# GpSimd prepares the next batch's context keys one tile at a time over four units, not two tiles at once

**Profiler page.** How to read it: one execution, slowest core, us unless ns; L and a number is a source line. 1 busy time by engine, 2 the same in 40 slices (tenths; PEclk the granted TensorE clock), 3 DMA queues, 4 the chain that set the end, 5 groups by cost and what they waited for, 6 DMA issues and landing times.

```text
span 812.5 us, 12057 instructions
## 1 busy us (share of the span) xinstructions
PE 738.4 (91%) x3764; PEld 581.2 (72%) x3764; DVE 573.1 (71%) x1111; ACT 438.1 (54%) x840; POOL 311.0 (38%) x368
## 2 busy tenths in 40 slices
PE   3956758999899998999989999899999999999997
PEld 3624347777667776678776777777888888888886
DVE  4979565679856788577896887776666666566665
ACT  2678444766657666566675665544434343333332
POOL 4135645459745687456874666300000000000000
PEclk9969868999999999999999999999999999999999
DMA  7800000000000000000001000125333333333321
GB/s 265 335 0 2 13 1 1 1 1 2 1 14 0 0 0 0 13 0 0 0 0 39 1 1 1 40 69 162 94 121 114 121 96 116 117 118 101 107 80 53
DMA packets 24942, 44.65 MB, mean 55 GB/s; under 512 B 2704, under 2 KB 9680, under 8 KB 24656
## 3 DMA queue, kind: packets, MB, share of 16 engines
q1 hardware_dynamic: 23376, 43.72, 16.6%
q10 hardware_dynamic: 1536, 0.56, 0.3%
HBM read 43.09 MB, written 1.18 MB: 54 GB/s over the span
## 4 chain that ended last, share of the span: by engine, by line
PE 66%; DVE 21%; ACT 5%; issue 5%; DMA 1%; DVEq 0%; SPq 0%; ACTq 0%
PE ps L892 14%; PE ps L894 13%; PE ps L893 13%; PE ps L1083 4%; PE ps L1085 4%; PE ps L1084 4%; DVE nmx L1629 3%; PE ps L1212 3%; PE ps L1142 3%; PE ps L1154 3%; DVE paT_lo L1545 3%; PE ps L1188 2%; DVE qf L1708 1%; DMA X<-in_x 1%; ACT pa L729 1%
## 5 line engine op out<-in xcount | busy, mean ns | idle before, releaser
L892 PE MATMUL ps<-lnT_hi,W_hi 128*128 128x512 f32 x272 | 106.0, 390 | 0.0
L562 POOL TENSOR_TENSOR pa<-pa,rin 128x384 f32<-128x384 f32 (+1 forms) x64 | 61.0, 953 | 117.6 <-DVE rin L1647 117.5
L893 PE MATMUL ps<-lnT_lo,W_hi 128*128 128x512 f32 x272 | 105.8, 389 | 0.0
L894 PE MATMUL ps<-lnT_hi,W_lo 128*128 128x512 f32 x272 | 105.8, 389 | 0.0
L836 ACT ACTIVATE aT_hi<-aT 128x512 fp32r<-128x512 f32 x68 | 43.0, 632 | 109.5 <-DVE aT L1572 109.4
L723 ACT ACTIVATE paT_hi<-ps 128x512 fp32r<-128x512 f32 x112 | 62.9, 597 | 67.6 <-PE ps L1212 67.4
L729 ACT ACTIVATE pa<-ps,nbq,qsc 128x384 f32<-128x384 f32 (+1 forms) x128 | 91.9, 730 | 5.7 <-DVE nbq L1636 5.7
L1545 DVE TENSOR_TENSOR paT_lo<-ps,paT_hi 128x512 fp32r<-128x512 f32 x112 | 73.3, 680 | 18.1 <-ACT paT_hi L723 18.1
L1545 DVE TENSOR_TENSOR aT_lo<-aT,aT_hi 128x512 fp32r<-128x512 f32 x68 | 47.1, 693 | 47.2 <-ACT aT_hi L836 47.2
L1831 DVE TENSOR_TENSOR hT<-hT,cb 128x512 f32<-128x512 f32 x64 | 44.3, 692 | 41.1 <-ACT hT L830 38.2
L1212 PE MATMUL ps<-identf,pa 128*128 128x128 f32 x448 | 62.8, 277 | 10.9 <-DVE paT_lo L1545 10.4
(11 more groups left out here) (259 smaller groups left out, 1853.6 us busy)
## 6 DMA issues: line engine op xcount, KB each, us to landing
cb<-c_rows SPq DMA_DIRECT2D x64, 256.0 KB, 3.5
kst<-in_experts SPq DMA_DIRECT2D x34, 384.0 KB, 3.0
wq_raw<-in_wq SPq DMA_DIRECT2D x1, 2048.0 KB, 13.0
wo_raw<-in_wo SPq DMA_DIRECT2D x1, 2048.0 KB, 19.4
X<-in_x SPq DMA_DIRECT2D x4, 256.0 KB, 4.7
ctxT<-in_ctxT_in SPq DMA_DIRECT2D x1, 1024.0 KB, 11.8
ctx_sb<-in_ctx_in SPq DMA_DIRECT2D x1, 1024.0 KB, 13.7
out_dram<-X SPq DMA_DIRECT2D x4, 256.0 KB, 2.5
```

Source lines behind the costliest of these rows:

```text
L562: nc.gpsimd.tensor_tensor(pa[:, s, i, 0:n], pa[:, s, i, 0:n], rin[:, s, i:i + 1].to_broadcast([P, n]), ALU.mult).then_inc(pn_done, 1)
L892: mm(out, lhs[0], rhs[0], start=start, stop=False)
L893: mm(out, lhs[0], rhs[1], start=False, stop=False)
L894: return mm(out, lhs[1], rhs[0], start=False, stop=stop)
```

**Old kernel.**

| what | before |
|---|---|
| time, median of 3 runs | 813.84 us (813.52 to 814.15) |
| profiled execution, its own time | 814.27 us |
| its span | 812.5 us |
| TensorE busy | 738.4 us (91%) |
| VectorE busy | 573.1 us (71%) |
| ScalarE busy | 438.1 us (54%) |
| GpSimd busy | 311.0 us (38%) |
| GpSimd idle ahead of `pa` (L562, 64 instructions) | 117.6 us, of it 117.5 until VectorE's `rin` |
| stretch 208 to 311 us, one batch of attention | TensorE 97.74, VectorE 77.91, GpSimd 67.01 us busy |

**Task.**

```python
def rms_norm(x, w, eps=EPS):
    var = jnp.mean(jnp.square(x), axis=-1, keepdims=True)
    return x * jax.lax.rsqrt(var + eps) * w
...
k_ctx = (h_ctx_kv @ wk_ctx).reshape(B, T, NUM_KV_HEADS, HEAD_DIM)
k_ctx = rms_norm(k_ctx, k_norm_w)
...
k_full = jnp.concatenate([k_ctx, k], axis=1)
...
scores = jnp.einsum('blhd,bmhd->bhlm', q, k_full) * scale + mask
probs = jax.nn.softmax(scores, axis=-1)
```

**Modification.** Per batch change, before: in unit 5 one multiply, one add and one power make 16 scales, and in unit 6 two operations over 128x1024 elements scale and weight both context tiles. After: the scales of tiles 0 and 1 (8 columns) are made in unit 3, tile 0 is scaled and weighted in unit 4, the scales of tiles 2 and 3 are made in unit 5, tile 1 is scaled and weighted in unit 6. The two operations are over 128x512 elements each. Each piece has the same place in its unit as before: behind the query products and ahead of `qsc`. The chain of semaphore values is counted anew.

```diff
--- before.py
+++ after.py
@@ -531,22 +531,32 @@
                     if j == UB - 3 and not old:
                         pool.wait_ge(k_ssq, 4)
                         key_scales(2, 4).then_inc(krs_ready, 1)
-                    if j == UB - 3 and new and old:
-
+                    if new and old:
                         bn = b + 1
-                        pool.wait_ge(k_ssq, 4 * bn + 4)
-                        link(nc.gpsimd.tensor_tensor(kve[:, :], kss[:, :, :].rearrange("p c g -> p (c g)"),
-                                                     numbers[:, 2:3].to_broadcast([P, 16]), ALU.mult), kve_ready, 2 * bn - 1)
-                        link(nc.gpsimd.tensor_tensor(kve[:, :], kve[:, :], numbers[:, 3:4].to_broadcast([P, 16]), ALU.add),
-                             kve_ready, 2 * bn)
-                        nc.gpsimd.tensor_tensor(krs[:, :], kve[:, :], minus_half[:, :], ALU.pow).then_inc(krs_ready, 1)
-                    if j == UB - 2 and new and old:
-                        bn = b + 1
-                        pool.wait_ge(krs_ready, bn + 1)
-                        k4 = kst[:, 0:2, :].rearrange("p c (g d) -> p (c g) d", d=DH)
-                        link(nc.gpsimd.tensor_tensor(k4, k4, krs[:, 0:2 * NG].unsqueeze(2).to_broadcast([P, 2 * NG, DH]), ALU.mult),
-                             kc_normed, bn)
-                        nc.gpsimd.tensor_tensor(k4, k4, bc(nw[:, 1, :], 2 * NG), ALU.mult).then_inc(kf_ctx, 1)
+
+                        def scales(lo, hi, n):
+                            part, m = slice(lo * NG, hi * NG), (hi - lo) * NG
+                            pool.wait_ge(k_ssq, 4 * bn + hi)
+                            link(nc.gpsimd.tensor_tensor(kve[:, part], kss[:, lo:hi, :].rearrange("p c g -> p (c g)"),
+                                                         numbers[:, 2:3].to_broadcast([P, m]), ALU.mult), kve_ready, n)
+                            link(nc.gpsimd.tensor_tensor(kve[:, part], kve[:, part], numbers[:, 3:4].to_broadcast([P, m]), ALU.add),
+                                 kve_ready, n + 1)
+                            return nc.gpsimd.tensor_tensor(krs[:, part], kve[:, part], minus_half[:, 0:m], ALU.pow)
+
+                        def norm_ctx(i, n):
+                            k = heads(kst[:, i, :])
+                            link(nc.gpsimd.tensor_tensor(k, k, krs[:, i * NG:(i + 1) * NG].unsqueeze(2).to_broadcast([P, NG, DH]), ALU.mult),
+                                 kc_normed, n)
+                            return nc.gpsimd.tensor_tensor(k, k, bc(nw[:, 1, :], NG), ALU.mult)
+
+                        if j == 3:
+                            link(scales(0, 2, 4 * bn - 3), kc_normed, 3 * bn - 2)
+                        elif j == 4:
+                            norm_ctx(0, 3 * bn - 1)
+                        elif j == 5:
+                            scales(2, 4, 4 * bn - 1).then_inc(krs_ready, 1)
+                        elif j == 6:
+                            norm_ctx(1, 3 * bn).then_inc(kf_ctx, 1)
                     if j + 2 < UB and old or j + 2 >= UB and new:
                         pool.wait_ge(qss_done, u + 3)
                         link(nc.gpsimd.tensor_tensor(qve[:, s2, :], qss[:, s2, :], numbers[:, 1:2].to_broadcast([P, REP]), ALU.add), qve_ready, u + 3)
```

**Outcome.** The edit cost 1.1% of the run time.

The kernel became slower: 823.49 us (median of 4, 822.77 to 824.46) against 813.90 us before, a ratio of 1.0114 with a 95% interval of 1.0098 to 1.0131. That is 9.6 us more, 3.2 us for each of the three batch changes.

A forecast was written before the change was run, and what follows sets the result against it. The prediction took VectorE's chain, not GpSimd's share, to set the time at a batch change. About 0.5 us net gained at each of three changes made 1.5 us, from 813.84 to 812.3 us, range 810.6 to 814.5.

The forecast's parts named there:

- the shorter power in unit 5: Unit 5: power 1.04 us shorter, so GpSimd's scaling of probabilities might start first and hold VectorE's own-key work, 0.5 us.
- the sum: Over the three batch changes: 3 x 0.5 = 1.5 us gained, from 813.84 to 812.3 us.
- a hold in unit 4: Unit 4 at each batch change: tile 0's weighting on GpSimd might hold VectorE's qf, 0.5 us.
- the way to slower: Holds in units 5 and 4, 1.0 us per change, 0.5 net of the gain: 815.3 us; slower by over 0.2%: chance 0.17.
- unit 6: Unit 6 at batch changes: nbq about 1.2 us less, qf held some 0.6 us more, net about 0.5 us gained each.
- the work added in units 3 and 4: Units 3 and 4: about 2.3 us more GpSimd work each, counted as nothing because GpSimd idles 117.6 us ahead of the probabilities.

**Why the prediction was wrong.**

I predicted 812.3 us with a range of 810.6 to 814.5; the measured time is 823.49 us.

- **The main cause.** The change takes a 16-column power of 2.91 us out of unit 5 and puts one of 1.65 us in its place (a unit is one group of four query heads on 128 rows, units 5 and 6 are `j == 5` and `j == 6` in the diff). GpSimd then comes to the scaling of the probabilities 0.22 us ahead of VectorE's sum on the own keys (those made from the rows themselves); before, it was 0.14 us behind. Both read tiles in SBUF, the on-chip memory, and the one that began second took longer, by about what the first still had to run. GpSimd stays ahead of its old place for the rest of the unit, so VectorE's sum takes 1.16 us (before 0.67), its scaling 1.73 (1.20), its product by the cosines 1.21 (0.68), a product by the sines 1.04 (0.41), and `nbq`, the small bias for the softmax, 1.12 (0.51). VectorE's results reach TensorE late, TensorE stands idle for 3.4 us at each batch change, and its granted clock falls behind that; about two thirds of the 9.6 us are this lower clock. With the short power alone the kernel took 822.00 us; with the change whole but the full power put back it took 813.21 us; with the change whole and GpSimd made to wait for VectorE's sum it took 812.61 us, 0.25% less than the kernel before.

- **The step that failed: the shorter power in unit 5 was put at nothing in the sum.** I saw that GpSimd would start on the probabilities earlier and named it, with a hold in unit 4, only as the way to slower: 0.5 us a change for each, 815.3 us in all, in a case that had a chance of 0.17. It is what happened, at three batch changes out of three, and it cost 3.2 us a change. The trace of the kernel before gave the margin: the two instructions stood 0.14 us apart, and the power is 1.26 us shorter. A shift larger than the margin turns the order, since the reciprocals that GpSimd waits for are ready ahead of VectorE's sum. I had also priced it as one hold, where five instructions of VectorE in units 5 and 6 became longer, by 2.55 us in all when the one that became shorter is counted in.

- **The term that was missing: TensorE's clock.** The sum and the way to slower both left it out. VectorE's delay left TensorE idle for 3.4 us in unit 6, where before it had waited 0.9, 0.7 and 1.0 us with work between. Behind it the granted clock was at its lower level (1.2 GHz) for 13.7 us over the three changes. With TensorE kept busy by matmuls that nobody reads, the clock stayed at 1.00 and the kernel took 817.07 us. So about 6.4 us of the loss are the clock and about 3.3 us the delay itself. The Trainium skill, page "TensorE: Matmul & The Clock Gate", section "HAM oscillation — how this bites in real kernels", describes this pattern: matmul bursts with long waits between them fall back to the lower clock each time. This case's trace agrees, with 0.53 of full speed from 208 to 211 us.

- **What held: unit 6.** I forecast that in unit 6 `nbq` would be free of GpSimd (1.36 us to 0.15), that `qf`, VectorE's sum of the rotated query, would be held instead by about 0.6 us, and 0.5 us gained per change. Where the order in unit 5 was kept, nbq took 0.14 to 0.15 us and qf 1.31 to 1.32 us instead of 0.83, and TensorE's wait of 1.0 us for the own keys was gone, while its wait for qf grew from 0.7 to 1.2 us. With the wait added, the gain was 2.2 us, against 1.5 forecast, and in its profile each batch period (from the first value matmul of one batch to that of the next) was 0.6 us shorter (102.05 and 102.06 us, before 102.66 and 102.62), close to the 0.5 forecast per change. With the full power put back, the ratio of 0.9999 (0.9986 to 1.0013) shows no gain. In its profile one batch period was 101.98 us and the other, with the clock at 0.89 in part of it, 103.36. Whether such dips ate the gain in its other executions too is open.

- **What held: the work added in units 3 and 4.** I had counted nothing for it. The kernel with the full power put back has all of it and took 813.21 us, and GpSimd still idles 124.7 us ahead of the probabilities in the changed kernel (117.6 before). I had also feared that the weighting of tile 0 in unit 4 would hold qf. It didn't; GpSimd's and VectorE's timelines after:

```profile
178.28 1.29 POOL L550 TENSOR_TENSOR kst<-kst,nw 128x512 f32<-128x512 f32 x1
```

```profile
179.50 0.68 DVE L1718 TENSOR_TENSOR qf<-qf,qt 128x512 f32<-128x512 f32 x1
```

  The weighting ends as qf begins, and qf takes its usual 0.68 us.

- The Trainium skill, page "SBUF — State Buffer", section "Who interferes with whom", says that a VectorE instruction with two SBUF inputs contends with a GpSimd instruction that reads SBUF, that one with at most one SBUF input does not, that what they contend for is an exclusive lock, and that the order of issue, not the shape, decides who blocks. The trace agrees for the elementwise operations: the own-key scaling begun 0.09 us behind a GpSimd product of 1.28 us took 1.73 us, and the sum of squares with one SBUF input, begun at 201.29 us inside a GpSimd product (200.79 to 201.97), took 0.67 us as before. It does not agree for GpSimd's power, which reads SBUF too: it began first and held neither of the two VectorE instructions with two SBUF inputs that began inside it, as the last section shows. There the measurement decides.

**What to carry to other kernels.**

Where GpSimd and VectorE work on SBUF side by side, look for pairs of instructions that start within a few tenths of a microsecond of each other. Work taken from one of these engines ahead of such a pair can change who goes first, and a string of holds can cost more than the work saved; a wait that fixes the order may pay, as it did here (ratio to before 0.9975). And when a delay on another engine makes TensorE idle longer, price the clock too, at each place where it happens and not only at the first.

**What the runs showed of the hardware.**

- A wait added to GpSimd's program took the changed kernel from 1.14% slower than before to 0.25% faster.
- The 2.91 us power on GpSimd held nobody: in the kernel before it ran from 191.46 to 194.37 us, and meanwhile VectorE's `lnB_lo<-lnB,lnB_hi` at 192.15 took 0.68 us and its nbq at 193.74 took 0.15, both with two tiles in SBUF as inputs. The 2.73 us weighting, in contrast, held nbq for 1.2 us. So it isn't the length of a GpSimd instruction that decides. Whether the few columns of the power are the reason wasn't tried.
- The power over 8 columns took 1.65 us in the batch changes and 1.87 us in the two places ahead of them; I had used the 1.87.
- The same idle time cost more at one change than at another: about 3.5, 3.4 and 6.8 us at the lower clock followed in the changed kernel, though TensorE's idle time ahead of it was 3.44 us in all three.
- A shorter idle time brought the lower clock too: with the short power alone TensorE was idle for 2.95 us, and the mean clock behind it was 0.81 from 208 to 216 us.
